# Macaron block on eight cores: the output stores taken out of a final barrier, each behind its own tile, on three queues

**Profile.** The page is one execution under the profiler, slowest core; times in us unless marked ns, Lnnn a source line. Parts: engine busy times, 40 slices in busy tenths (PEclk is TensorE's granted clock), DMA queues, the critical chain, the costliest instruction groups (busy, mean ns, idle before and its releaser), DMA issues.

```text
span 3972.4 us, 35038 instructions; the slowest of 8 cores (3939.7 to 3972.4 us)
## 1 busy us (share of the span) xinstructions
PE 1258.0 (32%) x12112; PEld 620.6 (16%) x12112; DVE 1278.3 (32%) x2431; ACT 416.6 (10%) x1065; POOL 232.4 (6%) x314
## 2 busy tenths in 40 slices
PE   0554323321143333112342332033333210342254
PEld 0111001111121111112120111031101110221011
DVE  1222214344521234453122444531134444311221
ACT  0225100011000001110000011000000110000121
POOL 2000000000100000001000000100000001000100
PEclk9765655555555555555555555555555555555677
DMA  5001112201712221017213210352222109112102
GB/s 128 3 0 40 46 24 29 29 8 11 20 22 43 45 30 22 9 9 20 37 27 53 26 18 9 24 9 37 38 42 27 15 9 25 22 27 38 43 1 85
DMA packets 288893, 114.31 MB, mean 29 GB/s; under 512 B 207376, under 2 KB 264864, under 8 KB 288704
## 3 DMA queue, kind: packets, MB, share of 16 engines
q0 software_dynamic: 139504, 70.91, 19.5%
q1 hardware_dynamic: 112224, 32.70, 3.5%
q10 hardware_dynamic: 36992, 8.46, 1.1%
HBM read 146.87 MB, written 26.08 MB: 44 GB/s over the span
## 4 chain that ended last, share of the span: by engine, by line
PE 31%; DVE 24%; DMA 23%; issue 12%; ACT 6%; ACTq 2%; POOL 1%; DVEq 1%; SPq 1%; POOLq 0%
PE pp L250 31%; DMA wring<-woT 8%; DMA wring<-wqT 2%; DMA wring<-wkT 2%; DMA wring<-wvT 2%; DVE subtmp L943 2%; DMA scr_tc<-tcst 1%; ACTq L273 1%; DMA lgT<-scr_flat 1%; DMA wb<-scr_w 1%; ACT cacc L658 1%; DVE cacc L950 1%; DVE cacc L661 1%; DVE cacc L664 1%; DVE cacc L667 1%
## 5 line engine op out<-in xcount | busy, mean ns | idle before, releaser
L250 PE MATMUL pp<-x2s,wring 128*128 128x512 bf16 x768 | 338.0, 620 | 580.3 <-DMA wring<-wqT 110.7
L250 PE MATMUL pp<-wring,oT 128*128 128x512 bf16 x256 | 119.4, 621 | 386.6 <-DMA wring<-woT 386.6
L250 PEld LDWEIGHTS pp<-x2s,wring 128*128 128x128 bf16 x768 | 99.6, 139 | 818.2 <-issue 818.2
L649 DVE COPY rawt<-pp 128x512 f32<-128x512 f32 x96 | 66.3, 691 | 402.8 <-PE pp L250 402.8
L658 ACT ACTIVATE cacc<-rawt,cconvb,cconvw 128x512 f32<-128x512 f32 x96 | 78.0, 813 | 1047.3 <-DVE rawt L649 1047.3
L250 PE MATMUL pp<-big,xTt 128*128 128x512 bf16 x512 | 176.3, 507 | 21.4 <-ACT xTt L457 20.0
L250 PE MATMUL pp<-ci,xln 128*128 128x128 bf16 x384 | 79.4, 258 | 299.8 <-ACT xTt L457 247.7
L1221 DVE TENSOR_TENSOR R<-R,pp 128x512 f32<-128x512 f32 x32 | 20.6, 683 | 474.7 <-PE pp L250 474.7
L250 PE MATMUL pp<-stripB,stripA 16*16 16x16 bf16 x2048 | 53.9, 167 | 358.0 <-DMA stripB<-scr_t16t 308.3
L1146 ACT ACTIVATE ubf<-pp 128x512 bf16<-128x512 f32 x32 | 19.1, 597 | 1185.8 <-PE pp L250 1185.8
L250 PE MATMUL pp<-rbf,t32t 32*32 32x64 bf16 x512 | 116.1, 227 | 84.4 <-DVE rbf L1128 84.4
(11 more groups left out here) (153 smaller groups left out, 2374.8 us busy)
## 6 DMA issues: line engine op xcount, KB each, us to landing
wring<-woT POOLq DMA_DIRECT2D x64, 512.0 KB, 5.2
x2s<-scr_x2t SPq DMA_DIRECT2D x8, 1024.0 KB, 6.9
wring<-wqT POOLq DMA_DIRECT2D x16, 512.0 KB, 5.8
wring<-wkT POOLq DMA_DIRECT2D x16, 512.0 KB, 5.7
wring<-wvT POOLq DMA_DIRECT2D x16, 512.0 KB, 5.6
out<-R SPq DMA_DIRECT2D x16, 512.0 KB, 6.8
R<-x ACTq DMA_DIRECT2D x8, 512.0 KB, 11.0
R<-x POOLq DMA_DIRECT2D x8, 512.0 KB, 11.8
```

What stands on the lines that cost most here:

```text
L250: return e.matmul(out, lhsT, rhs, start=start, stop=stop, tile_position=tp)
L649: e_raw = self.dve(lambda e, pb=pb: e.tensor_copy(self.rawt[:, 3:3 + 512], pb[:, 0:512]), deps=(ev_last,))
```

**Timings so far.**

| | before |
|---|---|
| median of 3 runs | 3959.43 us (3951.17 to 3965.26) |
| the profiled execution | 3974.24 us, span of its slowest core (core 0) 3972.4 us |
| spans of the eight cores in it | 3939.7 to 3972.4 us |
| last VectorE operation on `R`, core 0 | starts at 3940.89 us, takes 0.69 us |
| output stores issued, core 0 | from 3942.9 us, 16 of 512 KB, all on SyncE |
| mean granted TensorE clock of the eight cores | 0.558 to 0.564 |

**Task.**

```python
x = x + 0.5 * ffn(layernorm(x))       # FFN 1
x = x + attn(layernorm(x))            # q,k,v projections, causal conv, gated delta rule, Wo
x = x + 0.5 * ffn(layernorm(x))       # FFN 2, same weights
return x

def ffn(x):                           # W_real, W_imag: 512x512, unfolded from G1, G2
    x_real, x_imag = split(x, 2)
    out_real = x_real @ W_real.T - x_imag @ W_imag.T + bias_real
    out_imag = x_real @ W_imag.T + x_imag @ W_real.T + bias_imag
    return concatenate([out_real, out_imag])
```

**Modification.** FFN 2 now keeps the two events of each tile's final additions in `ev_ffn2[i]`. The barrier is gone: the store of tile `i` waits for these two alone. The stores go round over the three queues: tiles 0, 3, 6, 9, 12, 15 on QS, tiles 1, 4, 7, 10, 13 on QG, tiles 2, 5, 8, 11, 14 on QA. The stores are still emitted behind all of FFN 2, so those of ScalarE stand behind its last FFN 2 instruction, while SyncE and GpSimd have nothing left after the loads of the FFN 2 weights. The closing instruction on GpSimd waits for all three queues.

```diff
@@ p_ln_ffn
             pre = s.barrier()
+            self.ev_ffn2 = [None] * NTT
...
             if which == 1:
                 self.ev_ffn[i] = evs[-1]
+            else:
+                self.ev_ffn2[i] = tuple(evs)
@@ p9_out
         s = self.s
-        deps = s.barrier()
+        qrr = (QS, QG, QA)
         for i in range(NTT):
-            self.dma(QS, self.out_x[i * 128:(i + 1) * 128, :], self.Rt[i][:],
-                     deps=deps if i == 0 else ())
-        self.s.emit("gpsimd", lambda e: e.engine_nop(), deps=(s.now(QS),), sig=EP)
+            self.dma(qrr[i % 3], self.out_x[i * 128:(i + 1) * 128, :],
+                     self.Rt[i][:], deps=tuple(self.ev_ffn2[i]))
+        self.s.emit("gpsimd", lambda e: e.engine_nop(),
+                    deps=(s.now(QS), s.now(QG), s.now(QA)), sig=EP)
```

**Predicted.** DMA engines bound the 30.8 us tail; with ScalarE's five stores (7.5 us), tile 15's and 3 to 5 us of closing left, the span ends 21 us earlier: from the median 3959.43 to 3938.5 us, range 3927 to 3948.

**After the run.** Run time went down by 0.53%.

| | before | after |
|---|---|---|
| median of 10 runs | 3960.27 us (3951.17 to 3969.45) | 3940.68 us (3929.89 to 3946.51) |
| ratio, 95% interval | | 0.9947 [0.9934, 0.996] |
| spans of the eight cores, profiled execution | 3939.7 to 3972.4 us | 3924.3 to 3938.1 us |
| last addition into `R` ends, eight cores | 3911.8 to 3941.6 us | 3914.6 to 3928.5 us |
| tail, eight cores (mean) | 27.9 to 30.8 us (29.6) | 9.5 to 10.2 us (9.8) |

The *tail* is the span of a core less the end of its last addition into `R`: on core 0 before, 3972.4 - (3940.89 + 0.69) = 30.8 us. It is the part of the kernel in which nothing is left but stores and the *closing*, the time from the landing of the last store to the end of the span. The stretch in the last row runs from the start of the first addition to the start of the last.

A forecast was written before the change was run, and what follows sets the result against it.

The forecast's parts named there:

- The bound in the tail: In the tail, the DMA engines limit the stores: share 1.02 to 1.03, 330 to 361 GB/s.
- Early stores hide in FFN 2 for nothing: In FFN 2, eleven stores on SyncE and GpSimd fit in idle DMA time and the matmuls keep their pace.
- The strongest way to the other side: Early stores compete with FFN 2 for SBUF, slow each tile by 1.5 us or more, giving 3962 us; given little chance.
- ScalarE's share stays in the tail: ScalarE's five stores are issued only behind its last copy, at 3936.2, and take 7.5 us from about 3938.
- The terms of the sum: In the tail: ScalarE's stores until about 3945.5, tile 15 until 3947 or 3948.4, closing 3 to 5 us, end near 3951.5.
- Tile 15's store: In the tail, ready at 3941.6, it ends at 3947, or about 3948.4 if it needs 6.8 us to land.
- The stores ahead of it: ScalarE's five stores, in the tail: 2.62 MB at 350 GB/s, 7.5 us from about 3938 to about 3945.5.
- The closing: At the end of the span, after the last landing: some 3 to 5 us, which no overlap removes.
- the forecast gain: On the tail: the span ends near 3951.5 instead of 3972.4 us, 21 us less, 0.5%.

**Why the prediction was right.**

The forecast was 3938.5 us, in a range from 3927 to 3948; the kernel took 3940.68.

**The main cause.** Before, 16 stores of 512 KB were issued behind a barrier at the very end, with every compute engine idle, and kept the DMA engines full (share 1.03) for some 23 us. Now ten of them run one by one while FFN 2 computes, ScalarE's five are issued during the last tile's matmuls, and only tile 15's comes behind the last addition, so about 20 of the 29.6 us of tail go: 9.8 us are left, and the time falls by 19.6 us (3960.27 to 3940.68). Three queues with the barrier put back took 3959.16 us against 3957.87 for the kernel before in the same comparison, ratio 1.0001; SyncE's one queue without the barrier took 3938.86, ratio 0.9952. So taking the barrier away from stores whose engine is free to issue them is all of the gain.

**The bound in the tail.** The forecast said that the DMA engines limit the tail, not the issuing. Right: with three engines issuing, the issue time fell from 17.5 to 5.9 us and the tail stayed (29.6 us before, 29.9 with the barrier put back).

**Early stores hide in FFN 2 for nothing.** Right. From the first to the last addition into `R`, FFN 2 took 202.6 us before and 201.0 after, means of eight cores, inside the cores' own spread. (That FFN 2 got faster isn't shown: two cores with 205.8 and 205.9 us raise the mean before, the other six average 201.5.) The strongest way to the other side, that the stores slow each tile by 1.5 us or more and give back 24 us, would have shown here. The forecast counted eleven stores inside FFN 2 and then tile 15's apart, but tile 15's is one of the eleven: ten run there. The sum isn't touched, since it has six stores in the tail. With 15 of the 16 stores left out altogether, the stretch was 201.2 us, against 201.0 with all 16 issued by SyncE. Those two kernels took 3938.16 and 3938.86 us, which the noise doesn't tell apart.

**ScalarE's share stays in the tail.** The forecast had ScalarE's five stores issued only behind its last copy. Right, and the weak spot of the change. ScalarE comes to them 5.6 us before the last addition ends in the profiled core (3928.47 - 3922.86), though the first of their tiles was final long before. With all 16 on ScalarE, and no barrier, the kernel took 3951.7 us and the tail was 22.1 us: most of the gain was gone. With none on ScalarE the tail was 7.8 us against 9.8, so the spreading over three queues is the part of the change that costs something.

**The terms of the sum.** The forecast had 9.9 us for the tail after; it was 9.6 on the slowest core and 9.8 in the mean. Two terms were off, and cancelled. Tile 15's store was to land 5.4 to 6.8 us after the last addition; it did after 4.1 (issued 0.07 us behind it, 4.0 to landing). The stores ahead of it began to move data some 4.8 us before the last addition ended, where the forecast had 3.6, and they went at 388 to 395 GB/s on this core, not 350. The closing was set at 3 to 5 us and took 5.6. That the total came within 0.3 us is in part luck. The tail before was taken from the slowest core, 30.8 us, where the mean is 29.6, which makes the forecast gain, 21 us, 1.2 us too large; the measured 19.6 us don't resolve that, their interval runs from about 16 to 26 us.

**Why the profiled spans must not be subtracted.** The spans of the slowest cores before and after differ by 34.3 us (3972.4 and 3938.1), the medians by 19.6. In the trace before, core 0 ended its last addition at 3941.6 us and core 6 at 3911.8, though they run the same program; after, the latest ended at 3928.5. That is 13.1 us of difference ahead of the tail; the other 21.2 are the two cores' tails (30.8 and 9.6). The cause of the 13.1 stays open. The four kernels of the experiments, with the same computation up to there, ended it at 3935.8, 3924.6, 3936.4 and 3928.7 us on their latest cores, so it varies by about as much between executions. The medians show no such difference: less the mean tail of its kernel, each of the six leaves 3929.3 to 3931.1 us (3930.7 before, 3930.9 after). The tail, read on eight cores, is the quieter measure: 7.7 us on all eight with one store left.

**What to carry to other kernels.**

A final store belongs behind the last write of its own tile, and on an engine that has nothing left to do. Both were needed here: the wait alone gained only 6.2 us (3957.87 to 3951.7) with the stores on ScalarE, and 19.0 (to 3938.86) with them on SyncE. Spreading the stores over queues gave nothing at a DMA share of 1.03; look at that share first, and if it is near 1, start the stores earlier instead. To size such a change, take what is left after the last compute instruction on every core, not the difference of two spans.

**What the runs showed of the hardware.**

- The closing, from the landing of the last store to the end of the span, is not nothing and not constant: 4.1 us before (last issue at 3959.5, 8.8 to landing, span 3972.4), 5.0 with one queue and with tile 15's store alone, 5.6 after the change. What sets it stays open.
- ScalarE's stores cost tile 15's, which another engine issues later, 1.3 us: 4.0 us to landing beside them, 2.7 without them (one queue). The other 0.6 us by which the tail is longer is in the closing (5.6 against 5.0).
- A DMA share of about 1 doesn't fix the rate. Over 18 us from 2 us after the first store's issue, the eight cores of the kernel before drained at 356 (core 0) to 405 GB/s (core 7), all at share 1.02 to 1.03. The lengths of their tails follow: the four cores at 356 to 366 GB/s have 30.3 to 30.8 us, the four at 387 to 405 have 27.9 to 29.4. With the barrier put back on three queues it is the same, 398 to 400 GB/s and 28.5 to 29.0 us on four cores, 362 to 372 and 30.9 to 31.2 on the others. What gives a core the higher rate stays open.
